# QKV of the next sequence between the maxima and the exponentials of this one

**Profile.** One profiled execution on the slowest core, in us unless ns is written; L12 is line 12 of the kernel. 1 busy time (PEld: TensorE's weight loads), 2 busy tenths in 40 slices (PEclk: granted clock), 3 DMA queues, 4 the chain that ended last, 5 costly groups with the idle time before them and its releaser, 6 DMA issues. The chain is left out here.

```text
span 2918.8 us, 33174 instructions
## 1 busy us (share of the span) xinstructions
PE 2155.6 (74%) x10088; PEld 1174.1 (40%) x10104; DVE 1568.0 (54%) x3290; ACT 1337.0 (46%) x2337; POOL 1096.1 (38%) x852
## 2 busy tenths in 40 slices
PE   4768686878779686777868687786868787686750
PEld 3132324444434444344534444353443444344540
DVE  4445555456575555646465554756455565734330
ACT  0637364545445454545545453554635454451110
POOL 1020342024363417424262334624173243704637
PEclk7678789999989898899979898898979989798985
DMA  4464425253633526352452536354263535323532
GB/s 108 123 136 137 76 93 106 66 110 113 133 93 89 127 77 139 91 121 98 115 118 68 118 107 139 84 116 111 80 133 86 111 113 128 93 69 110 171 103 58
DMA packets 222998, 311.28 MB, mean 107 GB/s; under 512 B 25056, under 2 KB 201696, under 8 KB 218992
## 3 DMA queue, kind: packets, MB, share of 16 engines
q1 hardware_dynamic: 91888, 139.24, 22.1%
q10 hardware_dynamic: 97920, 94.39, 11.0%
q0 software_dynamic: 33024, 75.53, 9.5%
HBM read 170.08 MB, written 138.48 MB: 106 GB/s over the span
## 5 line engine op out<-in xcount | busy, mean ns | idle before, releaser
L730 ACT ACTIVATE pt<-S 128x512 f32<-128x512 f32 x1024 | 548.2, 603 | 194.2 <-PE S L986 118.8
L968 PE MATMUL S<-ks,qs 96*128 96x512 bf16 x1024 | 349.8, 453 | 336.6 <-DMA ks<-part_rows 219.9
L719 ACT ACTIVATE pt<-S 128x1024 bf16<-128x1024 f32 x384 | 383.8, 1024 | 426.4 <-PE S L968 341.3
L859 PE MATMUL GU<-w_s,hT 128*128 x1536 | 425.4, 425 | 117.5 <-issue 94.5
L544 POOL TENSOR_TENSOR pt<-pt 128x512 bf16<-128x512 f32 (+1 forms) x128 | 145.6, 1158 | 774.2 <-ACT pt L746 774.2
L1165 DVE SCALAR_TENSOR_TENSOR ff<-ff,GU 128x256 f32<-128x256 f32 x256 | 107.2, 419 | 570.7 <-ACT ff L670 569.7
L571 POOL DMA_INDIRECT hs<-rows,idx x256 | 279.7, 1093 | 342.0 <-DVE idx L1447 267.2
L859 PEld LDWEIGHTS GU<-w_s,hT 128*128 128x128 f32 x1536 | 305.4, 208 | 219.3 <-issue 179.3
L986 PE MATMUL S<-qs,ks 98*128 98x512 bf16 x1024 | 336.6, 408 | 59.5 <-ACT pt L730 53.8
L1217 DVE TENSOR_TENSOR pt<-pt 128x2048 bf16<-128x2048 bf16 (+3 forms) x384 | 321.5, 837 | 10.1
L592 POOL DMA_INDIRECT gat<-ys,idx x256 | 251.3, 982 | 130.7 <-issue 120.5
(11 more groups left out here) (165 smaller groups left out, 2889.2 us busy)
## 6 DMA issues: line engine op xcount, KB each, us to landing
ys<-yst ACTq DMA_DIRECT2D x192, 256.0 KB, 2.3
hin<-hs ACTq DMA_DIRECT2D x168, 256.0 KB, 2.8
part_rows<-pt SPq DMA_DIRECT2D x64, 384.0 KB, 6.9
qs<-part_rows SPq DMA_DIRECT2D x96, 256.0 KB, 9.6
ks<-part_rows SPq DMA_DIRECT2D x96, 256.0 KB, 9.2
xa<-x SPq DMA_DIRECT2D x32, 512.0 KB, 4.0
hs<-yst SPq DMA_DIRECT2D x8, 1536.0 KB, 13.8
out<-xa SPq DMA_DIRECT2D x16, 512.0 KB, 3.0
```

What stands on the lines that cost most here:

```text
L719: act.activation(tiles_b[e % 2][:, 2 * j:2 * j + 2, :], S4[:, lo:lo + 2, :], ACT.Copy).then_inc(s_ra, 1)
L730: act.activation(pt[:, g % 2, j, :], S[s % 3], ACT.Exp, scale=SM_SCALE).then_inc(s_ex, 1)
L859: mm = pe.matmul(GU[:, t * C:(t + 1) * C], tokens[t][c], w_s[:, bass.ds(weights_at[n][t] + c * C, C)], start=(c == 0), stop=(c == CT - 1))
L968: mm = pe.matmul(banks[j], qs[0:ROWS, h, q * P:(q + 1) * P], ks[0:ROWS, h, :], start=True, stop=True)
```

**Timings so far.**

| what | value |
|---|---|
| time, median of 3 | 2910.87 us (2905.18 to 2915.85) |
| the profiled execution | 2920.57 us, its span 2918.8 us |
| busy PE / DVE / ACT / POOL | 2155.6 / 1568.0 / 1337.0 / 1096.1 us |
| mean granted TensorE clock | 0.873 of full speed |
| maxima (L968) idle on the stacked `ks`, `qs` | 219.9 us in 16 waits |
| folds of maxima (L1217) | 321.5 us, 837 ns each |
| DMA | 311.28 MB, mean 107 GB/s |

**Reference program.**

```python
h = _layernorm(x) * (1 + ca) + sa                     # LN1
qkv = h @ qkv_w.T + qkv_b                             # q, k, v: 16 heads of 16
q, k = _apply_rope(q), _apply_rope(k)
attn = softmax(einsum('bhnd,bhmd->bhnm', q, k) * scale)
x = x + ga * (einsum('bhnm,bhmd->bhnd', attn, v) @ proj_w.T + proj_b)
h = _layernorm(x) * (1 + cb) + sb                     # LN2
topk_idx, topk_weight = _gate(h)                      # 4 of 16 experts in 2 of 4 groups
y = sum over the 4 experts of weight * ((silu(h @ w_gate) * (h @ w_up)) @ w_down)
x = x + gb * (y + shared(h))
```

**Change tried.**

- QKV of sequence b+1 moves from the tail to two new positions, 6 (Q, K) and 7 (V), between the maxima and the exponentials; the exponentials move to positions 8 to 12, the tail to 13 to 15. V has two buffers; the score product of position 8 waits until the bias has been added to V of b+1.
- `qs` and `ks` are read back in halves of heads, the first at position 10 once half of the scores of b have been formed, the second at position 13 once all have. The maxima wait for the first half at their start, for the second at position 3.
- The bfloat16 parts have one buffer for Q and K in turn, so that K's copies wait for the store of Q's parts.
- LN1 runs two sequences ahead (positions 9 to 12, own x buffer `xl`).
- Router logits, group scores and expert choice of sequence b move from the tail of b into iteration b+1 (positions 4 to 9); the slots of a pair are found at positions 10 to 12, and scatters stand at 11, 12, 13 and 15 of the even iterations.
- Shared steps move from positions 0-3 to 4-7. Routed steps fill the rest, from iteration 3, position 3 on (it was iteration 2, position 10), and one more iteration is added at the end. Token and result buffers go from three to two.
- The gathers work on quarters of a pair and spread over positions of two iterations.

```diff
-EXP_GROUPS = {6: 4, 7: 3, 8: 3, 9: 3, 10: 3}
-ROWS_SLOT = (4, 7)
-LN1_STATS, LN1_ROWS, LN1_TURN, LN1_SPLIT = 6, 7, (8, 9), 10
-TAIL = 11
-BASE_SLOT = (2, 4)
+ROWS_SLOT = (4, 8)
+QKV_SLOT, V_SLOT = 6, 7
+EXP_GROUPS = {8: 4, 9: 3, 10: 3, 11: 3, 12: 3}
+LN1_STATS, LN1_ROWS, LN1_TURN, LN1_SPLIT = 9, 10, (10, 11), 12
+TAIL = 13
+STACK_SLOT = (10, 13)
...
-SHARED_POS = 4
-ROUTED_POS = POS - SHARED_POS
-LAG = 6
-HIN, YST = 3, 3
+SHARED_POS = range(4, 8)
+ROUTED_POS = [e for e in range(POS) if e not in SHARED_POS]
+BASE_SLOT = (6, 8)
+FIRST_STEP = (3, 3)
+HIN, YST = 2, 2
...
+def router_slots(b):
+    return (4, 5, 8, 9, 10, 10, 11, 12) if b < NB else (0, 1, 1, 2, 3, 3, 3, 4)
...
-ITERS = NB + 3
+ITERS = NB + 4
...
+            def stack(n, i):
+                if later(n):
+                    sp.wait_ge(s_st, TILES * (n - 1) + TILES // 2 * (i + 1))
+                own = slice(H // 2 * i, H // 2 * (i + 1))
+                for t in range(2):
+                    sp.wait_ge(s_prow[t], 32 * n + 32)
+                    for g in range(GROUPS):
+                        dst = (qs, ks)[t][g * HD:(g + 1) * HD, own, :].rearrange("d h n -> d (h n)")
+                        src = part_rows[t, (Q_PART, K_PART)[t][g], :, own, :].rearrange("d h n -> d (h n)")
+                        sp.dma_start(dst, src).then_inc(s_stk[i], 16)
...
-                scatters = {2: range(0, 6), 3: range(6, 12), 4: range(12, 18), 5: range(18, 24), 6: range(24, 28),
-                            7: range(28, 32)} if b % 2 == 0 and 2 <= b <= NB else {}
-                gathered = range(GROUPS_G + 1) if b % 2 and b >= 5 else ()
+                    scatters = {11: range(0, 8), 12: range(8, 16), 13: range(16, 24), 15: range(24, GATHERS)}
...
+                    gathered = {4: [0], 5: [1], 10: [2, 3], 11: [4, 5], 12: [6, 7], 13: [8], 14: [9], 15: [10]}
+                if b % 2 == 0 and b >= 6:
+                    gathered = {e: [11 + e] for e in range(6)}
...
+                    if t or n:
+                        act.wait_ge(s_prow[1 - t], 32 * (n + t))
+                    act.activation(parts[:, which, r, :], rope_a[r], ACT.Copy).then_inc(s_pa, 1)
...
                 if i >= 2:
                     bank_free(b, i - 2)
+                    if k == ring_of[HALF_SLOT][0]:
+                        pe.wait_ge(s_stk[1], 16 * STACK_DMAS * (b + 1))
                 elif i == 0:
-                    pe.wait_ge(s_stk, 16 * STACK_DMAS * (b + 1))
-                    if later(b):
-                        pe.wait_ge(s_la, 2 * b)
+                    pe.wait_ge(s_stk[0], 16 * STACK_DMAS * (b + 1))
...
                 if g == 0:
                     pe.wait_ge(s_mrow[0], 32 * b + 32)
-                    bank_free(b, PAIRS - 1)
+                    if b + 1 < NB:
+                        pe.wait_ge(s_vb, TT * (b + 2))
...
+                    if e == QKV_SLOT and more:
+                        qk(b + 1, 0)
+                        qk(b + 1, 1)
+                    if e == V_SLOT and more:
+                        v_proj(b + 1)
                     if e == TAIL and attends:
                         times_v(b, GRP - 1)
-                        if more:
-                            qk(b + 1, 0)
...
+                    if e == QKV_SLOT and more:
+                        rope(b + 1, 0)
...
+                    if e == QKV_SLOT and more:
+                        rope(b + 1, 1)
+                    if e == V_SLOT and more:
+                        v_bias(b + 1)
```

More of the change, by code:

```diff
@@ L115, in routed_next @@
 def routed_next(b, e):
-    step = step_at(b, e + 1) if e + 1 < POS else None
+    step = step_at(b, e + 1) if e + 1 < POS else step_at(b + 1, 0)
     return step[1] if step and step[0] == "routed" else None
@@ L165, in build @@
         pt = sb("pt", [P, 2, 4, N])
-        v_s = sb("v_s", [P, TT, H * VW + 32 - VW + 1])
+        v_s = sb("v_s", [P, 2, TT, H * VW + 32 - VW + 1])
+        parts = sb("parts", [P, 3, 2, N], BF16)
         h1_hi = sb("h1_hi", [P, CT, N], F32R)
@@ L235, in build @@
             .rearrange("p (c n) -> p c n", c=CT)
-        parts = [ptf[:, 3 * t:3 * t + 3, :].rearrange("p a n -> p (a n)").bitcast(BF16)
-                 .rearrange("p (j r n) -> p j r n", j=3, r=2) for t in range(2)]
         tiles_b = [ptf[:, i:i + FOLDED, :].rearrange("p a n -> p (a n)").bitcast(BF16)
                    .rearrange("p (j n) -> p j n", n=N) for i in (0, 8 - FOLDED)]
-        rope_a, rope_b = (ptf[:, 6, :], ptf[:, 7, :]), nrm[:, :]
-        v_heads = [v_s[:, t, 0:H * VW].rearrange("p (h d) -> p h d", h=H) for t in range(TT)]
-        scratch = on[:, :, :].rearrange("p q n -> p (q n)")
+        rope_a, rope_b = (on[:, 0, :], on[:, 1, :]), nrm[:, :]
+        v_heads = [[v_s[:, i, t, 0:H * VW].rearrange("p (h d) -> p h d", h=H) for t in range(TT)] for i in range(2)]
+        mod_g, mod_s = both[:, 0:C], both[:, C:2 * C]
+        scratch = tmp[:, :, :].rearrange("p t c -> p (t c)")
         at = [0]
@@ L366, in build @@
         steps_of_folds = FOLD_STEPS * len(MAX_SLOTS)
+        HALF_SLOT = next(e for e in MAX_SLOTS if min(ring_of[e]) >= PAIRS // 2)
         groups_of = {}
@@ L377, in build, with scattered @@
         RANKS_COPIED, SLOTS_KNOWN, EXPERTS_KNOWN = 1, 16, 20
+        def scattered(engine, p, halves=range(2)):
+            for i in halves:
+                engine.wait_ge(s_sc[i], 16 * (GATHERS // 2) * (p + 1))
         def stores_of(i, r):
@@ L398, in write_parts, with load_x_ln, load_x_res @@
                     if r == 0 and later(n):
-                        sp.wait_ge(s_stk, 16 * STACK_DMAS * n)
+                        for i in range(2):
+                            sp.wait_ge(s_stk[i], 16 * STACK_DMAS * n)
                     dst = part_rows[t, :, r * HALF:(r + 1) * HALF, :, :].rearrange("a d h n -> (d h) a n")
[L401 to L411, removed]
-                if later(b):
-                    sp.wait_ge(s_out, 16 * b)
[L415 to L424, removed]
+                    sp.dma_start(dst, parts[:, :, r, :]).then_inc(s_prow[t], 16)
+            def stack(n, i):
[8 more added lines that the diff above has]
+                        sp.dma_start(dst, src).then_inc(s_stk[i], 16)
+            def load_x_ln(n):
+                if n:
+                    sp.wait_ge(s_ht1, 2 * n)
+                sp.dma_start(xl[:, :, :], x_t[n]).then_inc(s_xln, 16)
+            def load_x_res(b):
+                if b:
+                    sp.wait_ge(s_out, 16 * b)
                 sp.dma_start(xa[:, :, :], x_t[b]).then_inc(s_xres, 16)
@@ L492, in iteration @@
                             load_weights(range(WEIGHT_DMAS // 2, WEIGHT_DMAS))
-                        if b and more:
-                            load_x_ln(b)
-                        load_rows(b)
[L496 to L501, removed]
-                    if more:
[L503 to L509, removed]
+                    if more and e == V_SLOT:
+                        write_parts(b + 1, 0)
+                    if attends and e == ROWS_SLOT[1]:
+                        shift_rows(b, 1)
+                    if e == BASE_SLOT[1] and 0 < b <= NB:
+                        store(b - 1)
+                        if attends:
+                            load_x_res(b)
+                    if more and e == V_SLOT + 2:
+                        write_parts(b + 1, 1)
+                    if more and e in STACK_SLOT:
+                        stack(b + 1, STACK_SLOT.index(e))
+                    if attends and e == TAIL:
+                        load_rows(b)
             sp.dma_start(c_raw.rearrange("p (c b) -> p c b", c=CT),
                          cT.rearrange("(c p) b -> p c b", p=P)).then_inc(s_c, 16)
-            sp.dma_start(xa[:, :, :], x_t[0]).then_inc(s_xln, 16)
+            load_x_ln(0)
             sp.dma_start(wmod_v, wmod.rearrange("(c p) n -> p c n", p=P)).then_inc(s_wmod, 16)
@@ L542, in remainders @@
                     pool.wait_ge(s_pa, k + 1)
-                    dst = rope_a[r] if which == 0 else parts[t][:, 2, r, :]
-                    pool.tensor_tensor(dst, rope_a[r], parts[t][:, which, r, :], ALU.subtract).then_inc(s_pp, 1)
+                    dst = rope_a[r] if which == 0 else parts[:, 2, r, :]
+                    pool.tensor_tensor(dst, rope_a[r], parts[:, which, r, :], ALU.subtract).then_inc(s_pp, 1)
             def rstd(n, s_ln, ve, r, s_r):
@@ L615, in weigh, with gathers @@
                     pool.wait_ge(s_out, 16 * seq + 16)
-                    pool.dma_start(out_t[seq], total, accum_op=ALU.add).then_inc(s_fin[half], 16)
-            def gathers(p, g):
-                if g < GROUPS_G:
-                    gather(p, g)
-                if g:
-                    weigh(p, g - 1)
+                    pool.dma_start(out_t[seq][:, tiles, :], total, accum_op=ALU.add) \
+                        .then_inc(s_fin[quarter % 2], 16)
+            def gathers(p, units):
+                for g in units:
+                    if g < GROUPS_G:
+                        gather(p, g)
+                    if g:
```

(143 more changed lines are left out.)

311 lines of the change are left out of this document (148 added, 163 removed).

**After the run.** New time over old: 0.955, so faster.

The changed kernel took 2782.38 us, median of 4 executions (2781.82 to 2790.08), beside 2913.36 us of the kernel before in the same comparison: a ratio of 0.955, with a 95% interval of 0.9504 to 0.9595. It is faster by 131 us. The profiled execution spans 2780.3 us (before: 2918.8), at a mean granted TensorE clock of 0.889.

What follows compares the result with a forecast made beforehand. Of a 171 us iteration, 13.9 us had all compute engines still, waiting on Q and K through DRAM. Sum: 2911 - 197 - 225 + 255 - 30 + 47 - 25 = 2736; forecast 2730 us, range 2610 to 2835.

Steps and rivals of the forecast that it cites:

- The stop and the shorter tail: Wait for Q and K before the maxima, fifteen times 13.1 us, minus 197; tail from five positions to three, minus 225.
- The gap: Between last maximum and first exponential: rotary, last fold, two expert gates and bias of V add 17 us per iteration, 255.
- The first term: Rotary between the last maximum and the first exponential, taken as 12.6 us from its first to its last operation.
- The estimate of 4: Between maxima and exponentials: last fold, two expert gates and bias of V add an estimated 4 us per iteration.
- The maxima: Maxima carry two more routed steps but lose the scatters, which kept GpSimd busy 41.2 us: 2 us off, 30 in all.
- The ends: After the attention: nine routed steps move there, at 5.2 us each, plus 47 us.
- The relief of iterations 2 and 3: Iterations 2 and 3 are relieved of the routed steps that move behind the attention: minus 25 us.
- The way to slower: Eight routed positions under exponentials and tail each wait 2.5 us for tokens or GpSimd: 300 us, near 3030; slower 0.09.

**Why the prediction was right, and where it was not.**

The kernel got faster, as forecast (2730 us, range 2610 to 2835), and took 2782.38 instead of 2913.36. The main cause is that the engines no longer stand still for Q and K on their way through DRAM. The maxima waited 219.9 us for them before and 24.1 after. In the old kernel, with the stores and reads left out after the first sequence, the time was 183 us lower; in the new one, with all reads moved behind the tail, it was 377 us higher, with 392.8 us of waiting (more than the old stop, as all reads began there). The second gain is that the maxima got 86 us shorter. The price was the gap that opened between the maxima and the first score product for the exponentials: 356 us more.

- **The stop and the shorter tail** were put at 197 and 225 us, 422 together. Measured: 807.5 us of tail and stop became 381.2, so 426. The old kernel without the stores and reads put 192.5 of that on the stop. This was right.
- **The gap** was put at 17 us per iteration, 255 in all: 12.6 for rotary, and an estimate of 4 for the last fold, two expert gates and the bias of V. It grew by 356 us. The first term held in size: with QKV and all that belongs to it left out after the first sequence, the gaps lost 192.5 us, 12.8 per iteration. That is partly luck. The 12.6 had a wait for GpSimd in the middle; in a gap of the new kernel the rotary operations stretch over 9.5 us, and GpSimd's remainders of Q lengthen the four folds beside them from 2.73 to 4.54. The estimate of 4 is the step that failed: the two positions without QKV still cost 163.6 us more than the old gaps, 10.2 for each of 16 iterations. The estimate added up four things of VectorE. In a gap of 14.2 us without QKV the chain of work that ended last went through 3.5 us of PE, 5.8 of VectorE (with the base of the residual, which the estimate left out) and 5.1 of PE, whose last eight matmuls took 3.49 us. That the gap hangs on VectorE's order as well was shown by the rotary of K on 8 of 512 columns: 41 us less, PE's wait for a gate down from 121.3 to 78.9 us.
- **The maxima** were to lose 30 us, as the scatters, read as the 41.2 us of GpSimd's work, left them. That reading was wrong: the row is of an odd iteration, in which GpSimd gathers and weighs expert results and scatters nothing. The maxima lost 85.9 us: 62 in the six odd iterations from 5 to 15, 23 in the six even ones from 4 to 14. In the odd ones the weighing had slowed VectorE: with the weighing shrunk to 8 of 256 columns, the old kernel's maxima lost 74.9 us, 67.6 of them there. The new kernel's maxima lost nothing when the weighing was shrunk alike, though GpSimd still weighs in the even ones (17 folds took 16.5 us there, and 11.7 with the weighing shrunk). Why that costs nothing now, and what made the even ones shorter, stays open.
- **The ends**: nine routed steps behind the attention were put at 47 us; the end grew by 39.7. The relief of iterations 2 and 3, put at 25 us, was not separated: from the first score product of iteration 2's maxima to that of iteration 4's it took 302.2 us before and 284.1 after. The 10.2 us gained before the first maxima were no term of the forecast.
- **The way to slower**, tokens or GpSimd holding up every routed step, did not come: the list of PE's waits in the changed kernel names none on the experts' tokens, and the exponentials got 11.9 us shorter. With the weighing shrunk, exponentials and tails lost another 32 us together, so that much of GpSimd's harm stands there.

Two errors that partly offset each other, +101 us in the gap and -56 in the maxima, make up most of the distance to the forecast; that it came so near is in part luck.

**What to carry to other kernels.**

To hide a round trip through DRAM, move its producer ahead by as much other work as the trip is long; but count what the producer's new place loses, as a position with only a serial chain in it costs the whole chain and not the busiest engine's sum. Before you say that an engine off the critical path costs nothing, lay its timeline beside that of the engine that sets the pace: GpSimd was busy for 38% of the span, and beside three of its operations four folds took three times as long. Then try what it costs: the same kind of slowing cost the old maxima some 75 us and the new ones nothing.

**What the runs showed of the hardware.**

GpSimd slowed VectorE more than I had expected. Four fold operations on bfloat16 took 2.73 us alone and 8.78 beside 7.72 us of GpSimd's arithmetic; an addition of 128x512 float32 took 692 ns with the weighing shrunk, and 1862 ns on average with all of it. GpSimd's indirect DMAs did not do this: in an even iteration with 24 of them in the maxima 17 folds took 11.7 us, against 22.4 beside the weighing. The Trainium skill, page "SBUF — State Buffer", section "Who interferes with whom", says that a VectorE instruction with two SBUF inputs contends with a GpSimd instruction that reads SBUF, and that one blocks until the other's instruction is done; the trace agrees, as these folds ended 0.6 us behind the last of three GpSimd operations.

PE's pace after a wait was a second cost: behind 6.89 us of standing in the gap eight expert matmuls took 3.78 us, where eight had taken 1.89 before it. The stretches of the two (length, busy PE, PEld, VectorE, ScalarE, GpSimd; granted clock, DMA share, GB/s):

```profile
1596.30:1598.20 1.90, 1.90 (x12) 1.69 (x10) 1.86 (x3) 1.53 (x4) 1.77 (x2) 1.00 0.00 0
1609.90:1613.50 3.60, 3.59 (x9) 2.70 (x10) 0.00 (x0) 0.00 (x0) 0.00 (x0) 0.50 0.00 0
```

The granted clock was 1.00 in the first and 0.50, the lower of TensorE's two levels (1.2 and 2.4 GHz), in the second.
